# A layer of causal-masked attention and a routed expert network: two head pairs and two network units per step

## The chip, the cores and the metric

One core of a Trainium2 chip runs the whole program. Its engines work side by side and wait for one another by semaphores: TensorE (PE) multiplies matrices and writes the eight banks of PSUM, VectorE (DVE) and ScalarE (ACT) read PSUM and compute, GpSimd (POOL) computes in SBUF and issues the indirect transfers, SyncE (SP) issues the others. The metric is the device time of one execution in microseconds (us).

## The reference

The input is 32 sequences of 256 tokens with 128 features. Every token is normalised (layer norm); attention with 16 heads of 64 and a network of experts both start from the normalised tokens, and their results are added to the input.

```python
xn = _layernorm(x, axis=-1)
# attention
q = einsum('bld,hdk->bhlk', xn, Wq) + bq        # k and v alike
scores = einsum('bhqd,bhkd->bhqk', q, k) / sqrt(dk)
attn = softmax(scores + mask, axis=2)           # over the queries
out = einsum('bhqk,bhkd->bhqd', attn, v)
attn_out = heads(out) @ Wc + bc
# network: 8 routed experts, 2 chosen per token, and one shared expert
h = (xt @ w1[e].T + b1[e]) * (xt @ w3[e].T + b3[e])
a = min(h[::2], 7) * sigmoid(1.702 * min(h[::2], 7)) * (clip(h[1::2], -7, 7) + 1)
y = a @ w2[e].T + b2[e]                         # weighted by the gate's softmax
x = x + attn_out + routed + shared
```

## The kernel before, in words

**Steps.** The eight pairs of heads of a sequence are eight steps; the 32 sequences make 256 steps, and every engine's program is written out step by step in one fixed order. In step s, PE (`sequence`, L982) computes the scores of pair s (`scores`, L922), the attention values of pair s-1 (`values`, L946), the query and key projection of pair s+2 (`project_qk`, L908), in every second step the value projection of two pairs (`project_v`, L936), and the output projection of pair s-2 (`out_projection`, L962). A projection in fp32r is three matmuls (`three`, L794 to L796): the weights are split in a high and a low part, and so are the tokens. Scores and values are f32, two passes each; the two heads of a pair lie in the two halves of the array. The softmax runs over the queries, so its sums belong to keys, and VectorE scales the value rows by their inverse before the values (`scale_values`, L1251).

**Units.** The network's work is cut into units of 128 tokens of one expert. The shared expert has two units a sequence (steps 0 and 1, tokens from xT). After the routing, 144 tiles of 128 gathered token rows are the routed units, in steps 2 to 7 of sequences 7 to 30. A unit passes through the steps: gather (POOL), turn of the gathered rows on PE (`turn_xu`), split into high and low part (ScalarE and VectorE), first layer (`unit_in`, three matmuls of 512 columns into the bank p_h), bias and product on VectorE (`unit_product`, L1265: the addition hb, then the product hgl), clip, tanh on ScalarE, two more VectorE operations, turn (`unit_turn`, L891), copy (L732), second layer (`unit_out`, L904 and L905 into the bank p_t), weighting on ScalarE (`weigh`, L740, result yu), and an adding indirect transfer to memory (`add_tile`, L621).

**PSUM banks.** p_qk (queries and keys of a pair), p_v, p_s0 and p_s1 (scores of either head), p_o (values, and turned gathered rows), p_acc (output projection), p_h (first layer), p_t (turns and second layers).

**Early work.** Before the first step PE turns the shared expert's weights, and a first group of four token tiles. In the first 40 steps, between the attention's work: 15 more groups of four tiles are normalised on POOL (`normalise`, L391), turned (`turn_xn`), split, stored transposed, and multiplied with the gate's weights (`gate`); VectorE sums the two parts of the logits (`sum_logits`). Statistics for the normalisation run on VectorE (L1074, L1078). Eight experts' weights are turned and split. Two halves of the tokens are routed by some 50 small VectorE operations each, spread over the steps by `routing_stages`, and their slot lists scattered by POOL.

**The order of a step on PE** in the routed stage, in short:

```python
scores(b, s)
load_expert(u.r, u.j)
values(*pair_before(b, s, 1), u)
unit_turn(unit(b, s - 1), b, s)
unit_in(u, par)
project_qk(b, s + 2, par)
project_v(b, (s + 1) // 2, par)      # in odd steps
out_projection(*pair_before(b, s, 2))
turn_xu(nxt, b, s)
unit_out(out_u, b, s)
```

**What the values wait for:** `v_scaled` of their pair, `heads_ready` of the pair before (p_o must be read out), and `xuT_lo` of the unit of this step, whose turned rows also lay in p_o. ScalarE's step holds qk_evac (L700), the exponentials of both heads (L711, four, with an accumulator read after each), the copies of aT, heads (L720) and gathered rows (L724), tanh (L728) and the weighting.

## Time and profile before

| | us |
|---|---|
| median of 3 runs | 1244.62 (1243.55 to 1245.52) |
| the profiled execution, its own time | 1244.43 |
| its span, first to last instruction | 1242.7 |
| PE busy | 1140.0 (92%) |
| VectorE busy | 1004.4 (81%) |
| ScalarE busy | 926.4 (75%) |
| POOL busy | 631.5 (51%) |

The granted TensorE clock is 0.988 of full speed over the span. Matmuls overlap in the engine's pipeline, so a busy PE says little by itself: the time from the start of one matmul to the start of the next says what it costs. The span is that of the profiled execution; the time of an execution has a little more around it.

### The profile page before, as it was taken

What the parts mean: (1) busy time and instruction counts of PE and PEld (TensorE: products, weight loads), DVE (VectorE), ACT (ScalarE), POOL (GpSimd) and SP (SyncE); (2) the same over time, 40 slices, a digit from 0 to 9 for tenths busy, and PEclk for the clock granted to TensorE, in tenths of its full rate; (3) what the DMA queues carried; (4) which work ended last, traced back from release to release, by engine and by line L of the source; (5) the groups of instructions that cost most, each with busy time, mean ns of one, the idle gap of its engine ahead of it and who ended that gap; (6) DMA issues with size and microseconds to landing.
All of it is one profiled execution on the core that took longest, in us unless ns stands there. A gap on an engine that the chain in (4) does not pass through costs nothing.

```text
span 1242.7 us, 33213 instructions
## 1 busy us (share of the span) xinstructions
PE 1140.0 (92%) x9202; PEld 957.1 (77%) x9202; DVE 1004.4 (81%) x4430; ACT 926.4 (75%) x3571; POOL 631.5 (51%) x669
## 2 busy tenths in 40 slices
PE   1889798899999999999999999999999999999996
PEld 1778676677888888888888888888888888888884
DVE  5777977866888888888888888888888888888883
ACT  2777576577777877777877777877777877877875
POOL 1334287775577765445444454454454544454531
PEclk9999899899999999999999999999999999999999
DMA  9786431001122222222222222322222212222213
GB/s 218 208 261 203 112 99 36 15 18 19 29 35 28 31 36 38 33 36 29 35 35 36 34 35 27 99 37 36 33 36 27 37 31 34 34 37 27 35 20 79
DMA packets 93855, 71.13 MB, mean 57 GB/s; under 512 B 19959, under 2 KB 86974, under 8 KB 93406
## 3 DMA queue, kind: packets, MB, share of 16 engines
q0 software_dynamic: 38208, 23.38, 15.2%
q1 hardware_dynamic: 47150, 41.45, 11.3%
q10 hardware_dynamic: 8320, 4.19, 1.3%
q8 instruction: 81, 1.33, 0.4%
q14 instruction: 96, 0.79, 0.2%
HBM read 42.33 MB, written 35.03 MB: 62 GB/s over the span
## 4 chain that ended last, share of the span: by engine, by line
PE 70%; DVE 13%; issue 7%; ACT 5%; SPq 2%; POOL 1%; DMA 1%; DVEq 1%; POOLq 0%; ACTq 0%
PE p_s L930 13%; PE p_o L957 13%; PE p_acc L967 7%; PE p_qk L794 4%; PE p_qk L796 4%; PE p_qk L795 4%; PE p_t L891 4%; ACT probs L711 4%; PE p_h L794 3%; PE p_h L795 3%; PE p_h L796 3%; DVE masked_s L1234 3%; PE p_t L904 3%; PE p_v L796 2%; PE p_v L794 2%
## 5 line engine op out<-in xcount | busy, mean ns | idle before, releaser
L711 ACT ACTIVATE probs<-masked_s,neg_max 128x256 f32<-128x256 f32 (+1 forms) x1024 | 455.5, 447 | 169.4 <-DVE neg_max L1234 163.2
L1234 DVE CUSTOM_DVE_ANT_0 masked_s<-p_s,mask 128x256 f32<-128x256 f32 (+1 forms) x1024 | 305.4, 353 | 46.9 <-PE p_s L930 45.8
L621 POOL DMA_INDIRECT sum_dram<-yu,slot x144 | 229.1, 1591 | 203.0 <-ACT yu L740 160.6
L957 PE MATMUL p_o<-probs,vs 128*64 128x256 f32 (+1 forms) x2048 | 225.6, 340 | 55.1 <-DVE vs L1256 35.6
L606 POOL DMA_INDIRECT xu<-xn_dram,slot x144 | 150.0, 1042 | 223.7 <-PE p_o L859 122.8
L930 PE MATMUL p_s<-qk 64*128 64x256 f32 (+1 forms) x2048 | 237.6, 351 | 0.1
L957 PEld LDWEIGHTS p_o<-probs,vs 128*64 128x64 f32 x2048 | 132.0, 137 | 126.8 <-DVE vs L1256 78.1
L700 ACT ACTIVATE qk<-p_qk,bqk 128x256 f32<-128x256 f32 x512 | 212.8, 471 | 5.1 <-DMA bv_bb<-in_L_attn_bv 3.7
L930 PEld LDWEIGHTS p_s<-qk 64*128 64x128 f32 x2048 | 177.0, 186 | 34.7 <-issue 3.4
L1270 DVE TENSOR_TENSOR hb<-p_h,b 128x512 f32<-128x512 f32 x208 | 143.3, 689 | 68.7 <-PE p_h L796 68.3
L711 ACT ACTIVATION_READ_ACCUMULATOR probs<-masked_s,neg_max 128x1 f32 x1024 | 194.1, 190 | 0.0
L967 PE MATMUL p_acc<-wc,headsT 128*128 128x128 f32 x1024 | 157.1, 276 | 2.5 <-DVE yout L1297 1.6
L794 PE MATMUL p_qk<-xT,wqkv 128*128 128x256 f32 x512 | 150.4, 294 | 3.7 <-DVE xT L1353 2.0
L587 POOL DMA_INDIRECT slots_dram<-pairs,slot_row x128 | 126.1, 985 | 39.7 <-issue 37.8
L796 PE MATMUL p_qk<-xT,wqkv 128*128 128x256 f32 x512 | 144.9, 283 | 0.0
L795 PE MATMUL p_qk<-xT,wqkv 128*128 128x256 f32 x512 | 144.0, 281 | 0.0
L967 PEld LDWEIGHTS p_acc<-wc,headsT 128*128 128x128 f32 x1024 | 136.6, 192 | 4.3 <-issue 3.0
L728 ACT ACTIVATE th<-gmin 128x128 f32<-128x128 f32 x208 | 64.4, 309 | 91.7 <-DVE gmin L1276 91.7
L794 PEld LDWEIGHTS p_qk<-xT,wqkv 128*128 128x128 f32 x512 | 97.6, 191 | 20.0 <-issue 7.9
L1256 DVE TENSOR_TENSOR vs<-vb,rdenom 128x256 f32<-128x256 f32 x256 | 107.4, 420 | 2.3 <-DVE rdenom L1249 0.3
L795 PEld LDWEIGHTS p_qk<-xT,wqkv 128*128 128x128 f32 x512 | 97.6, 191 | 8.8
L391 POOL TENSOR_SCALAR xg<-xg,moments,rstd 128x128 f32<-128x128 f32 x60 | 50.0, 867 | 103.1 <-DMA xg<-in_L_attn_source 88.5
(154 smaller groups left out, 2378.7 us busy)
## 6 DMA issues: line engine op xcount, KB each, us to landing
xnT_dram<-xnT SPq DMA_DIRECT2D x32, 256.0 KB, 3.0
xT<-xnT_dram SPq DMA_DIRECT2D x30, 256.0 KB
xg<-in_L_attn_source SPq DMA_DIRECT2D x16, 256.0 KB, 3.8
xs<-in_L_attn_source ACTq DMA_DIRECT2D x8, 512.0 KB, 6.0
xn_dram<-xg SPq DMA_DIRECT2D x16, 256.0 KB, 3.9
sum_dram<-yout POOLq DMA_DIRECT2D x32, 128.0 KB
xu<-xn_dram,slot POOLq DMA_INDIRECT x144, 2.6
sum_dram<-yu,slot POOLq DMA_INDIRECT x144
```

Source lines behind the costliest of these rows:

```text
L606: pool.indirect_dma_start(out=xu[:, u.j % 2, :], out_offset=None, in_=xn_dram[:, :], in_offset=bass.IndirectOffsetOnAxis(ap=slot[:, u.j, 0 ...
L621: pool.indirect_dma_start(out=sum_dram[:, :], out_offset=bass.IndirectOffsetOnAxis(ap=slot[:, u.j, 0:1].bitcast(U32), axis=0), in_=yu[:, u ...
L700: ins = act.activation(qk[:, p % 2, j, :], p_qk[:, j * L:(j + 1) * L], ACT.Identity, bias=bqk[:, j, p:p + 1])
L711: ins = act.activation(probs[:, p % 2, hh, cols], masked_s[:, p % 2, hh, cols], ACT.Exp, bias=neg_max[:, p % 2, hh, kt:kt + 1], scale=-1.0 ...
L794: pe.matmul(dst, stat[0], mov[0], start=start, stop=False, **kw)
L795: pe.matmul(dst, stat[1], mov[0], start=False, stop=False, **kw)
L796: return pe.matmul(dst, stat[0], mov[1], start=False, stop=stop, **kw)
L930: ins = pe.matmul(p_s[hh][:, QOFF[kt]:QOFF[kt] + QCOLS[kt]], qk[rows, p % 2, 1, kt * P:(kt + 1) * P], qk[rows, p % 2, 0, kt * P:L], start= ...
L957: ins = pe.matmul(p_o[rows, kt * P:L], vs[:, p % 2, kt, rows], probs[:, p % 2, hh, QOFF[kt]:QOFF[kt] + QCOLS[kt]], start=(kt == 0), stop=( ...
L967: ins = pe.matmul(p_acc[:, tt * P:(tt + 1) * P], headsT[:, p % 2, tt * P:(tt + 1) * P], wc[:, p, :], start=(p == 0 and tt == 0), stop=Fals ...
L1234: ins = dve.tensor_tensor_reduce(out=masked_s[:, p % 2, hh, cols], in0=p_s[hh][:, cols], in1=mask[:, 0:QCOLS[kt]], scale=-SCALE, scalar=-M ...
L1270: dve.tensor_tensor(hb[:, :], p_h[:, :], b13[:, at], ALU.add).then_inc(h_biased, 1)
```

## The change

The step becomes a step of two pairs (a "duo" `k` of 128; four a sequence), with two units of the network: the shared expert's two in the first step of a sequence, two routed tiles in each of the other three.

- **Order.** PE's step is now: expert numbers, scores of both pairs, first layer of the first unit, query and key projections of both pairs of step k+1, values of step k-1, output projection of k-2, second layers of k-2, turns of the activations of k-1 and of the gathered rows of k+1, first layer of the second unit, value projection of k, and, early, gate, turn of the next group and counting.
- **Banks.** p_qk holds the first pair's queries and keys, and then the two second layers' outputs; p_v holds the second pair's queries and keys, and then the values; p_sa and p_sb the scores of the first 128 keys of either head, p_sk those of the second 128 keys of both; p_o the values of both pairs, then the turned activations and gathered rows; p_h also the groups' turns and the gate. p_t is gone.
- **Biases in the matmuls.** The normalised features of a token sum to zero, so one of the 128 is not needed. Row 127 of every first-layer, query, key, value and gate weight is subtracted from the others (by a matmul with `pivot` for queries, keys and values, on POOL in `fix_w13` for the experts), the feature 127 is set to 1, and the bias takes the freed row. The additions of bias (hb, vb, and the bias in ScalarE's qk_evac) and the transfers that spread the biases over the partitions are gone.
- **Product.** ScalarE copies the second half of the first layer (h3) to SBUF, and VectorE multiplies p_h with it. Clips, tanh and the later steps take both units in one instruction; so do the copies of activations and gathered rows.
- **Early work.** Groups are turned in the steps of `group_turns`; weights in `w13_turns`; the routing's stages stand at the end of VectorE's steps 9 to 14 and 22 to 27. POOL reads the slot numbers in place (the copy `slot` is gone).

The core of the diff (the older functions of the same names go):

```diff
-R_PER_SEQ = STEPS - 2
...
+D_PER_SEQ = DS - 1
...
+        group_turns = (0, 1, 2, 4, 5, 6, 8, 9, 10, 14, 16, 17, 18, 20, 21)
+        w13_turns = (2, 3, 6, 7, 10, 11, 14, 15)
...
+        max_at, first_at, second_at = (9, 22), (10, 23), (11, 24)
+        count_at, place_at, place_second_at = (12, 25), (13, 26), (14, 27)
...
+            def fix_w13(e):
+
+                n = 0 if e == E else e + 1
+                pool.wait_ge(raw_13_in[1 if e == E else e % 2], 32 if e == E else 32 * (e // 2 + 1 + e % 2))
+                pool.wait_ge(b13T_ready, 1)
+                w = w13_raw(e)
+                pool.tensor_tensor(w[:, :, :, 0:ROW], w[:, :, :, 0:ROW], w[:, :, :, ROW:P].to_broadcast([P, 2, 2, ROW]),
+                                   ALU.subtract).then_inc(raw_13_less, 1)
+                pool.wait_ge(raw_13_less, n + 1)
+                pool.tensor_copy(w[:, :, :, ROW], b13T[:, :, :, e]).then_inc(raw_13_fixed, 1)
...
+            def dstep(k):
+                g = group_at(k)
+                if g is not None:
+                    normalise(pool, g)
+                e = at(w13_turns, k + 1)
+                if e:
+                    fix_w13(e)
+                for i in range(2):
+                    if duo(k + 2).routed:
+                        gather(duo(k + 2), i)
+                    if duo(k - 3).routed:
+                        add_tile(duo(k - 3), i)
...
+            def dstep(k):
+                u = duo(k)
+                if duo(k - 3).routed:
+                    weigh(duo(k - 3))
+                if group_at(k - 1) is not None:
+                    split_xnT(group_at(k - 1))
+                if u.there:
+                    copy_h3(u, 0)
+                qk_evac(k + 1, 0)
+                qk_evac(k + 1, 1)
+                exps(k, 0)
+                heads_evac(k - 1)
...
+                exps(k, 1)
+                if duo(k + 1).routed:
+                    split_xu(duo(k + 1))
+                exps(k, 2)
+                if u.there:
+                    copy_h3(u, 1)
+                exps(k, 3)
+                if duo(k - 1).there:
+                    evac_aT(duo(k - 1), duo(k + 1))
...
+                if u.there:
+                    tanh(u)
...
+            def turn_xn(g, k):
+                bank = p_h if g else p_sk
+                pe.wait_ge(xn_done[g > 0], max(g, 1))
+                if g:
+                    pe.wait_ge(logits_ready, g)
+                    pe.wait_ge(hgl_done, units_to(k))
...
+                if x == 0:
+                    if k >= 1:
+                        pe.wait_ge(qk_ready, 2 * k - 1)
+                    u = duo(k - 4)
+                    if u.routed:
+                        pe.wait_ge(yu_ready, 2 * u.r + 2)
+                elif k >= 2:
+                    pe.wait_ge(v_scaled, k - 1)
...
+                first_keys(0, 0)
+                second_keys(0, 1)
+                second_keys(1, 1).then_inc(scores_second, 1)
+                first_keys(1, 0).then_inc(scores_first[0], 1)
+                first_keys(0, 1)
+                pe.wait_ge(scores_second, 2 * k + 1)
+                second_keys(0, 0)
+                first_keys(1, 1).then_inc(scores_first[1], 1)
+                second_keys(1, 0).then_inc(scores_second, 1)
...
+            def load_experts(u):
+                if u.r % RD == 0:
+                    pe.wait_ge(rt, RT_STEPS * (u.r // RD + 1))
+                for i in range(2):
+                    expert[u.r % 3, i] = pe.value_load(tile_expert[0:1, 2 * u.r + i:2 * u.r + i + 1], min_val=0, max_val=E - 1)
...
+            def dstep(k):
+                u = duo(k)
+                if u.routed:
+                    load_experts(u)
+                scores(k)
+                if u.there:
+                    unit_in(u, 0, k)
+                project_qk(k + 1, 0)
+                project_qk(k + 1, 1)
+                values(k - 1)
+                out_projection(k - 2)
+                if duo(k - 2).there:
+                    unit_out(duo(k - 2), k)
+                if duo(k - 1).there or duo(k + 1).routed or k in w13_turns or k in w2_turns:
+                    pe.wait_ge(heads_ready, k)
+                if duo(k - 1).there:
+                    unit_turn(duo(k - 1))
+                if duo(k + 1).routed:
+                    turn_xu(duo(k + 1))
+                if k in w13_turns:
+                    turn_w13(at(w13_turns, k), p_o)
+                if k in w2_turns:
+                    turn_w2(at(w2_turns, k))
+                if u.there:
+                    unit_in(u, 1, k)
+                if group_at(k - 1) is not None:
+                    gate(group_at(k - 1))
+                project_v(k)
+                if group_at(k) is not None:
+                    turn_xn(group_at(k), k)
...
+            def dstep(k):
+                u = duo(k)
+                mask_and_max(k, 0)
+                mask_and_max(k, 1)
+                if group_at(k - 1) is not None:
+                    split_xnT(group_at(k - 1))
+                if u.there:
+                    unit_product(u, 0)
+                mask_and_max(k, 2)
+                mask_and_max(k, 3)
+                if duo(k + 1).routed:
+                    split_xu(duo(k + 1))
+                if k > DS and k % DS == 1:
+                    finish(k // DS - 1)
+                if u.there:
+                    unit_product(u, 1)
+                    unit_clip(u)
+                invert_denom(k)
+                scale_values(k)
+                if u.there:
+                    unit_gate(u)
+                    unit_clip_linear(u)
+                    unit_linear(u)
+                if at(w13_turns, k) is not None:
+                    split_w13(at(w13_turns, k), p_o)
+                g = stats_at(k)
...
+                if group_at(k - 1) is not None:
+                    sum_logits(group_at(k - 1))
```

## Rows read from the trace of the kernel before

**Rows 1.** The page, 40 slices: PE's busy tenths and granted clock.
```profile
PE   1889798899999999999999999999999999999996
...
PEclk9999899899999999999999999999999999999999
```

**Rows 2.** Busy time by stage: window, length, engines, clock, DMA share.
```profile
core 0: us, PE busy (x) PEld busy (x) DVE busy (x) ACT busy (x) POOL busy (x), PEclk, DMA share, GB/s
0.00:34.56 34.56, 7.14 (x36) 6.13 (x36) 15.87 (x83) 8.19 (x16) 6.08 (x20) 1.00 0.94 210
34.56:303.60 269.04, 237.23 (x1919) 196.47 (x1918) 205.61 (x912) 184.92 (x682) 153.53 (x166) 0.96 0.39 110
303.60:1200.40 896.80, 865.35 (x7002) 730.49 (x7001) 761.51 (x3337) 708.87 (x2780) 464.75 (x480) 1.00 0.23 35
1200.40:1242.70 42.30, 30.32 (x251) 24.02 (x249) 21.40 (x101) 24.46 (x95) 7.15 (x5) 0.94 0.26 62
```

**Rows 3.** PE's waits, early stage (first row), routed stage: total, times, longest.
```profile
PE p_o L957 <- DVE vs L1256: 20.3, 27, 1.9
...
PE p_o L957 <- issue: 18.6, 50, 0.4
PE p_o L957 <- DVE vs L1256: 12.0, 23, 0.7
```

**Rows 4.** PE's timeline, one routed step: start, busy us, instruction.
```profile
705.20 0.92 PE L930 MATMUL p_s<-qk 64*128 64x256 f32 x8
706.05 0.87 PE L957 MATMUL p_o<-probs,vs 128*64 128x256 f32 x8
706.85 0.33 PE L891 MATMUL p_t<-ident,act_a 128*128 128x128 f32 x1
706.94 0.48 PE L794 MATMUL p_h<-w,xuT 128*128 x1
...
707.72 0.28 PE L794 MATMUL p_qk<-xT,wqkv 128*128 128x256 f32 x1
...
708.42 0.61 PE L967 MATMUL p_acc<-wc,headsT 128*128 128x128 f32 x4
708.87 0.27 PE L859 MATMUL p_o<-ident,xu 128*128 128x128 f32 x1
708.97 0.39 PE L904 MATMUL p_t<-w2T,aT 128*128 x2
...
709.35 0.49 PE L930 MATMUL p_s<-qk 64*128 64x256 f32 x2
```

**Rows 5.** PE's timeline, a routed step with a wait before its values.
```profile
699.86 0.92 PE L930 MATMUL p_s<-qk 64*128 64x256 f32 x8
701.18 0.44 PE L957 MATMUL p_o<-probs,vs 128*64 128x256 f32 x2 [0.40 <-issue]
```

**Rows 6.** ScalarE by line and shape: busy us, mean ns, idle before.
```profile
L711 ACT ACTIVATE probs<-masked_s,neg_max 128x256 f32<-128x256 f32 x512 | 258.7, 505 | 169.4 <-DVE neg_max L1234 163.2 <-PE p_o L957 4.8 <-issue 1.5
...
L711 ACT ACTIVATE probs<-masked_s,neg_max 128x128 f32<-128x128 f32 x512 | 199.3, 389 | 0.0
...
L720 ACT ACTIVATE headsT<-p_o 128x256 f32<-128x256 f32 x256 | 93.9, 367 | 1.8 <-PE p_o L957 1.6
...
L740 ACT ACTIVATE yu<-p_t,slot 128x128 f32<-128x128 f32 x144 | 51.9, 360 | 4.2 <-PE p_t L905 2.5 <-DMA sum_dram<-yu,slot 0.6
...
L695 ACT ACTIVATE xnT<-p_t 128x512 fp32r<-128x512 f32 x16 | 9.5, 595 | 12.9 <-PE p_t L831 12.9
```

**Rows 7.** VectorE by line and shape: bias addition, product, statistics.
```profile
L1270 DVE TENSOR_TENSOR hb<-p_h,b 128x512 f32<-128x512 f32 x208 | 143.3, 689 | 68.7 <-PE p_h L796 68.3
...
L1272 DVE TENSOR_TENSOR hgl<-hb 128x256 f32<-128x256 f32 x208 | 88.5, 426 | 7.1
...
L1074 DVE BATCH_NORM_STATS2 stats<-xs 128x6 f32<-128x128 f32 x64 | 13.1, 276 | 0.0
```

**Rows 8.** POOL, the same view: the normalisation of 128 columns.
```profile
L391 POOL TENSOR_SCALAR xg<-xg,moments,rstd 128x128 f32<-128x128 f32 x60 | 50.0, 867 | 103.1 <-DMA xg<-in_L_attn_source 88.5 <-DVE rstd L1089 14.6
```

More of the change, by code:

```diff
@@ L654, in _ @@
+            for k in range(LAST + 3):
+                dstep(k)
         @block.scalar
@@ L815, in _ @@
+            ins.then_inc(bias13_turned, 1)
+            for i in range(3):
+                pe.wait_ge(raw_qkv_in[i], 16)
+                if i == 2:
+                    pe.wait_ge(qkv_lo, 1)
+                for k, bank in enumerate(qkv_banks[i]):
+                    ins = pe.matmul(bank[:, :], pivot[:, :], raw[:, i, 512 * k:512 * (k + 1)], start=True, stop=True)
+                ins.then_inc(qkv_turned, 1)
+            turn_w13(E, p_sa)
             pe.wait_ge(first_raw_in, 32)
+            pe.wait_ge(gate_fixed, 1)
@@ new lines, in project_v @@
+            def project_v(k):
+                if k >= LAST:
+                    return
+                b, d = divmod(k, DS)
+                if k + 1 < LAST:
+                    pe.wait_ge(qk_ready, 2 * (k + 1) + 2)
+                else:
+                    pe.wait_ge(v_scaled, k)
+                cols = slice(d * 2 * P, (d + 1) * 2 * P)
+                for kt in range(KT):
+                    dst = p_v[:, kt * 2 * P:(kt + 1) * 2 * P]
+                    ins = three(dst, [xT[b % 2][:, part, kt * P:(kt + 1) * P] for part in range(2)],
+                                [w[:, 2, cols] for w in wqkv], start=True, stop=True)
+                ins.then_inc(v_proj, 1)
@@ L1033, in _ @@
-            turn_xn(0, 0, 0)
+                    for i in range(2):
+                        ins = pe.matmul(p_acc[:, i * P:(i + 1) * P], aT[:, u.n % 2, i, :], w2T[:, E * P:], start=False, stop=False,
+                                        skip_group_check=True)
+                    ins.then_inc(out_done, 1)
+                    return
+                if k + 1 < LAST:
+                    pe.wait_ge(qk_ready, 2 * (k + 1) + 1)
+                where = [bass.ds(expert[u.r % 3, i] * P, P) for i in range(2)]
```

1030 lines of the change are left out of this document (450 added, 580 removed).

## The prediction

> **What bounds the kernel now.** I read the slices of the span first [rows 1]: TensorE (PE) is at 9 tenths in nearly every slice after the first quarter, and its granted clock is 9 tenths or more but for two early slices at 8. Then the stages, cut at the first scores matmul of steps 0, 56 and 248 (the printed starts of those matmuls) [rows 2]: 34.56 us before the first step, 269.04 for the 56 early steps (sequences 0 to 6, with the weights' turns, the gate and the routing in them), 896.80 for the 192 routed steps, 42.30 for the last sequence and the tail. The routed stage is 72% of the span, so it is priced first. There a step is 896.80 / 192 = 4.67 us and a sequence 37.37.
>
> One step without a value projection, from its scores to the next scores [rows 4], goes in slots (start to next start): scores 0.85, values 0.80, turn of the activations 0.09, first layer of a unit 0.78, query and key projection 0.70, output projection 0.45, turn of the gathered rows 0.10, second layer 0.38: 4.15 in all, and PE never pauses. The value projection, in every second step, is six matmuls of the shape of the query projection, 0.70. Eight steps are 8 x 4.15 + 4 x 0.70 = 36.0, so a sequence loses about 1.4 us to waits, 33 us over the stage. The table of waits puts 18.6 + 12.0 us of it on one place, the values behind the scores [rows 3]; [rows 5] show one such wait, 1.32 from scores to values where 0.85 is the slot. That is what the change can win in the routed stage, besides shorter slots. The early stage is looser: the same slots without routed units (8 x 2.80 + 4 x 0.70 = 25.2 us of pairs and 2 x 1.25 of shared units in a sequence, 194 for seven) and some 25 us of turns and gates (15 groups of 12 matmuls and ten turns of four, 0.11 each) make 219 of its 269, so 50 are waits, 20.3 of them again the values on the scaled values [rows 3].
>
> **The change part by part.** The program's order becomes 128 steps of two pairs and two units. On PE a routed step holds 2 x 0.78 of first layers, 2 x 0.70 of query and key, 0.70 of values' projection, 0.90 of output projection, 0.76 of second layers, 0.18 and 0.20 of turns: 5.70 us, nothing removed. Scores and values are the two slots that can shrink. The output projection's four passes of 128 columns take 0.45, 0.11 each; a pair's scores are, for each head, two passes of 256 and two of 128, so 0.66 if both heads run side by side, and the slot is 0.85 [rows 4]: 0.19 lies around it, 0.14 around the values. Run once for two pairs instead of twice, the slots are between 1.51 and 1.70, and between 1.46 and 1.60. I take 1.60 and 1.50, so 8.80 us a step, with 8.67 and 9.00 as ends. The Trainium skill, TensorEngine Tiling (Array Packing), Key Properties, says that a change of tiling mode drains the engine. By that rule the 0.19 and 0.14 are drains and the sum would be 8.67; no row here shows the drain by itself.
>
> The wait that stood behind the scores goes: first layer and both projections now run between scores(k) and values(k-1), 2.2 us of cover, and these values need a softmax that began a step earlier. What is late next is ScalarE. The biases move into the matmuls (a constant row), so VectorE loses the hb addition (0.689 a unit) and the vb addition of the same width; what it keeps, eight masks, two products of 0.426 [rows 7], one wide scaling and the wide clips, is some 6 us of 8.8, hidden. ScalarE gets two copies of h3 a step and wider evacuations. By mean durations [rows 6]: eight exponentials 4 x 0.505 + 4 x 0.389 = 3.58, three 512-wide copies 3 x 0.595, h3 2 x 0.367, the gathered rows, the activations and tanh some 0.37 each, the weighted outputs 2 x 0.360: 7.9 us of 8.8. It fits, but one loop goes through it. The second layers now write into p_qk, so the next query projection waits for the weighted outputs (yu), and behind that wait stands all of PE. From there: projections 1.40, values 1.50, output projection 0.90, second layers 0.76, both turns 0.38 on PE (4.94), then on ScalarE the gathered rows 0.37, two short exponentials 0.78, h3 0.37, two more 0.78, the activations 0.37, tanh 0.37, two weighted outputs 0.72 (3.76): 8.70 and two handovers. That is as long as PE's own 8.80. I take 8.85 a step: 96 x 8.85 = 850, 47 us less than 896.80. Ends: 832 at 8.67, 883 at 9.20.
>
> Two expert numbers are read ahead of the scores instead of one behind them; what hides this is the queue of matmuls that PE still has to run, 0.7 of value projection, and I put 0 to 0.3 a step into the ends. POOL loses the slot copies, keeps 144 gathers and 144 additions; two additions now stand in one step, in order, but it has room (busy 464.75 us of the 896.80 [rows 2]). SP loses the broadcast of the biases and moves past nothing that PE waits for there.
>
> **The early stage** is where the change costs. A group's turn (turn_xn) waits for the sum of the logits of the group before, since both use p_h. Before, an own step lay between; now, in nine steps (1, 2, 5, 6, 9, 10, 17, 18, 21), gate and next turn stand in the same step, and the sum stands on VectorE behind the scaling of that step's values, so behind its whole softmax. Such a step drains: scores 1.6, both projections to 3.0, evacuations to 3.7, exponentials 3.58 and the heads' copy 0.6 to 7.9, scaling 0.69 (the width of hb [rows 7]) and the sum to 9.1, the turn 0.5: 9.6 us where PE has some 7.4. Steps 2, 6 and 10 add a weight split (0.85), steps 1 and 2 eight statistics of 0.276 and their means before it (2.3): 9 steps, 94 us. The five steps with a shared unit and a turn wait for the second product: 10.5, 52 us. Routing adds on VectorE 6 to 8 us behind each of eight steps, in operations of 256 columns like the product's 0.426 [rows 7], where the two pairs' slack takes about half: nine steps of 10, 90 us. Five others at 7.4: 37 us. Together 273; with some of it at the lower clock, as now (0.96 in this stage [rows 2]), 280 against 269, ends 250 and 300. POOL has a new subtraction per expert of four times the width of the normalisation (0.867 [rows 8]), one step ahead of its turn: at most 3.5 us each, hidden but for the first.
>
> **Start and tail.** The first expert's weights, POOL's fix of them (0.9 to 3.5) and the pivot matmuls come before the first turn: 34.56 becomes 37.5 (35 to 40). The tail ends with two pairs' softmax instead of one, but the last sequence has fewer waits: 42.3 becomes 40.3 (39 to 43).
>
> **Sum.** 37.5 + 280 + 850 + 40.3 = 1207.8, and the profiled execution took 1244.43 for a span of 1242.7, so 1.7 around it: 1209.5. That execution lies 0.2 below the median of the three runs, 1244.62, which is nothing.
>
> **The rivals.** (a) The early waits close as the routed ones do: the logits' sum comes early enough, because PE is behind anyway. Then the early stage is near its 219 plus some 25, 245, and the total 1174. For it: VectorE is at 205.61 of 269.04 now [rows 2] and loses its additions. Against it: the order inside the step is fixed, the sum stands last. Chance 0.15. (b) The loop over p_qk is longer than PE's work. It decides from 9.2 us a step on, where the 35 us that the sum saves over all are spent on 96 steps (0.365 each); at 9.4 the total is 1262, slower. For it: the loop's 8.70 counts no handover, and it holds some ten operations that could each add 0.05 to 0.1. Against it: ScalarE's means come to 7.9, so a late start is made up within the 0.9 left of a step, and of the loop only operations that really follow one another count. Chance 0.13. (c) The scores lose their overlap, since lengths beside one another now differ and the second keys of both heads share one bank: the pieces one after another are 2 x 1.32 + 0.19 = 2.8 instead of 1.6, 128 x 1.2 = 154 us, 1363. The Trainium skill, TensorEngine Tiling (Array Packing), Restrictions and Gotchas (Gotcha 1), says that two row tiles can't write one bank at once, which speaks against this layout. A wait in the middle of the scores keeps them apart, with 256-wide work of the other head before it. Chance 0.03. (d) The early drains let the clock fall more often: 35 us more, 1245, no change. Chance 0.09. (e) Only the order changes and the freed slots turn into the same wait elsewhere (value loads, turn of the gathered rows): the routed stage at 9.1, 1233. Chance 0.08.
>
> **How the numbers follow.** The forecast's own case, 1185 to 1235, has 0.52. Range 1165 to 1262: it leaves out part of (a), part of (b) and (c). A measurement of this kernel tells about 0.2% from no change, 2.5 us. Faster by more: 0.52 + 0.15 + 0.08 + a third of (d), 0.78. Slower: 0.13 + 0.03 and part of (d), 0.17. Within: 0.05.
>
> **What would show it.** Right: the interval between first scores of two steps in the routed stage 8.7 to 9.0, no idle time ahead of the values, at most 0.1 ahead of p_qk; early steps with a turn behind a gate near 10 us, with PE waiting for logits; 36 to 39 us before the first scores. Wrong: PE idle at p_qk released by yu (rival b); a scores slot over 1.8 (c); early steps below 8.5 (a); a granted clock under 0.93 in the early stage (d).

## The result and the profile after

The changed kernel takes 1249.69 us (median of 5 runs, 1249.06 to 1252.94) where the kernel before took 1244.62 in runs beside it: ratio 1.0051 [1.0036, 1.0066]. It is slower by some 5 to 6 us, where the forecast was 1209, with 0.17 for slower.

The page after (PE's busy tenths and granted clock, 40 slices), which answers to [rows 1]:

```profile
PE   4777988897899999999999999999999999999996
...
PEclk9788988998999999999999999999999999999998
```

The clock, at 9 tenths in eight of the first ten slices before, is at 7 or 8 tenths in six of them now. Then the stages (window, length, the five engines' busy time, clock, DMA share, GB/s), cut at the first scores of steps 0, 28 and 124, as in [rows 2]:

```profile
0.00:31.69 31.69, 13.43 (x44) 8.46 (x44) 17.84 (x90) 7.95 (x17) 9.26 (x30) 0.90 1.05 244
31.69:325.65 293.96, 240.12 (x1902) 205.82 (x1901) 167.23 (x777) 171.35 (x587) 110.53 (x159) 0.91 0.32 90
325.65:1203.62 877.97, 852.33 (x6994) 724.37 (x6994) 536.45 (x2405) 677.31 (x2426) 454.98 (x366) 1.00 0.23 35
1203.62:1247.60 43.98, 32.48 (x279) 27.28 (x278) 17.69 (x87) 24.45 (x92) 11.97 (x8) 0.92 0.30 64
```

| stage | before [rows 2] | forecast | after |
|---|---|---|---|
| start | 34.56 | 37.5 (35 to 40) | 31.69 |
| early | 269.04 | 280 (250 to 300) | 293.96 |
| routed | 896.80 | 850 (832 to 883) | 877.97 |
| last sequence and tail | 42.30 | 40.3 (39 to 43) | 43.98 |

So the routed stage won 19 us of the 47 that were forecast, and the early stage lost 25 instead of 11. The waits of PE after (total us, times, longest), first of the early stage, then of the routed one, answer to [rows 3]:

```profile
PE p_h L794 <- issue: 21.7, 9, 5.0
PE p_h L794 <- DVE hgl L1244: 7.6, 5, 4.0
PE p_o L756 <- ACT headsT L665: 7.1, 3, 4.3
...
PE p_qk L748 <- ACT yu L693: 19.0, 46, 0.7
PE p_o L956 <- DMA xu<-xn_dram,slots: 5.1, 6, 1.2
```

L794 is a group's turn. Nine times, 21.7 us in all, it waits where the program makes it wait for the sum of the logits (the profile names no releaser; experiment 1 shows that it is this sum). The two rows below it are the same turn behind a shared unit's product, and the turn of an expert's weights behind the copy of the heads. The values no longer wait in the routed stage; instead the query projection into p_qk (L748) waits for the weighted outputs, 46 times.

PE's timeline of one routed step after (start, busy us, instruction, idle time before it with its releaser), which answers to [rows 4, 5]:

```profile
704.90 0.48 PE L847 MATMUL p_sa<-qk 64*128 64x256 f32 x1
...
706.41 0.50 PE L748 MATMUL p_h<-w,xuT 128*128 x1
...
707.77 0.36 PE L748 MATMUL p_qk<-xT,wqkv 128*128 128x256 f32 x1 [0.40 <-ACT yu L693]
...
708.55 0.29 PE L748 MATMUL p_v<-xT,wqkv 128*128 128x256 f32 x1
...
709.35 1.52 PE L902 MATMUL p_o<-probs,vs 128*64 128x256 f32 x16
710.80 1.16 PE L916 MATMUL p_acc<-wc,headsT 128*128 128x128 f32 x8
711.80 0.61 PE L971 MATMUL p_qk<-w2T,aT 128*128 x4
...
712.42 0.41 PE L949 MATMUL p_o<-ident,act_a 128*128 128x128 f32 x2
712.66 0.38 PE L956 MATMUL p_o<-ident,xu 128*128 128x128 f32 x2
712.80 0.48 PE L748 MATMUL p_h<-w,xuT 128*128 x1
...
713.58 0.28 PE L748 MATMUL p_v<-wqkv,xT 128*128 128x256 f32 x1
...
714.38 0.48 PE L847 MATMUL p_sa<-qk 64*128 64x256 f32 x1
```

Read as slots, start to next start: scores 1.51, first layer 0.80 (in this step 1.36, with the wait), queries and keys 0.78 and 0.80, values 1.45, output projection 1.00, second layers 0.62, turns 0.38, first layer 0.78, value projection 0.80. The step is 9.48 long. The four steps of a sequence are 8.85, 9.49, 9.28 and 8.64 us, 36.25 together (37.37 before); only sequences 14 to 16 are clearly longer, 38.3 to 38.8. The mean step of the stage is 9.15.

What holds the weighted outputs is on ScalarE. Its timeline in the same step, and its wait in the routed stage from sequence 17 on (total, times, longest):

```profile
713.84 0.38 ACT L670 ACTIVATE xuT<-p_o 128x256 fp32r<-128x256 f32 x1 [1.26 <-PE p_h L750]
...
716.50 0.62 ACT L693 ACTIVATE yu<-p_qk,slots 128x128 f32<-128x128 f32 x2
716.99 0.39 ACT L674 ACTIVATE h<-p_h 128x256 f32<-128x256 f32 x1
```

```profile
ACT xuT L670 <- PE p_h L750: 50.1, 42, 1.3
```

PE turns the gathered rows at 712.66 and starts its next work, the second first layer, at 712.80. But ScalarE copies the rows (xuT) at 713.84 only, released by the last matmul of that first layer (L750). The line ahead of the copy (L669) waits for it: there is one buffer xuT, and that first layer still reads this step's rows in it. In the kernel before xuT had a half for each of two successive units (`u.q`); now the two units of one step take both halves, so that nothing is left for the next step.

### The profile page after: what moved, and what is told of

Same layout as the page of the kernel before. It is cut to its first block and busy times, and to the rows that moved or that the text cites. A ratio compares the mean times of both kernels' runs of the same rounds, so it can differ in the third digit from the quotient of the medians.

```text
span 1247.6 us, 29208 instructions
## 1 busy us (share of the span) xinstructions
PE 1138.4 (91%) x9216; PEld 965.9 (77%) x9216; DVE 739.2 (59%) x3358; ACT 881.1 (71%) x3118; POOL 586.7 (47%) x562
## 5 line engine op out<-in xcount | busy, mean ns | idle before, releaser
L558 POOL DMA_INDIRECT sum_dram<-yu,slots x144 | 230.7, 1602 | 301.1 <-DMA sum_dram<-yu,slots 155.3
L852 PE MATMUL p_sk<-qk 64*128 64x128 f32 x1024 | 176.6, 295 | 0.0
L545 POOL DMA_INDIRECT xu<-xn_dram,slots x144 | 143.8, 998 | 62.0 <-issue 39.6
L847 PE MATMUL p_sa<-qk 64*128 64x256 f32 x512 | 152.9, 421 | 3.8 <-DVE neg_max L1215 3.8
L852 PEld LDWEIGHTS p_sk<-qk 64*128 64x128 f32 x1024 | 150.2, 196 | 6.2
L847 PE MATMUL p_sb<-qk 64*128 64x256 f32 x512 | 139.0, 394 | 0.0
L1215 DVE CUSTOM_DVE_ANT_0 masked_s<-p_sk,mask 128x128 f32<-128x128 f32 x512 | 117.1, 285 | 0.0
L1215 DVE CUSTOM_DVE_ANT_0 masked_s<-p_sa,mask 128x256 f32<-128x256 f32 x256 | 97.6, 419 | 21.1 <-PE p_sa L847 20.7
L748 PE MATMUL p_qk<-xT,wqkv 128*128 128x256 f32 x256 | 79.5, 311 | 21.4 <-ACT yu L693 19.2
L1215 DVE CUSTOM_DVE_ANT_0 masked_s<-p_sb,mask 128x256 f32<-128x256 f32 x256 | 97.8, 420 | 0.3
```

What stands on the lines that cost most here:

```text
L545: pool.indirect_dma_start(out=xu[:, u.r % 2, i, :], out_offset=None, in_=xn_dram[:, :], in_offset=bass.IndirectOffsetOnAxis(ap=slots[:, t, ...
L558: pool.indirect_dma_start(out=sum_dram[:, :], out_offset=bass.IndirectOffsetOnAxis(ap=slots[:, 2 * u.r + i, 0:1].bitcast(U32), axis=0), in ...
L748: pe.matmul(dst, stat[0], mov[0], start=start, stop=False, **kw)
L847: return pe.matmul(p_s[hh][:, x * L:(x + 1) * L], qk[rows, x, 1, 0:P], qk[rows, x, 0, :], start=True, stop=True, skip_group_check=True)
L852: return pe.matmul(p_sk[:, (2 * hh + x) * P:(2 * hh + x + 1) * P], qk[rows, x, 1, P:L], qk[rows, x, 0, P:L], start=True, stop=True, skip_g ...
L1215: ins = dve.tensor_tensor_reduce(out=masked_s[:, x, hh, cols], in0=scores, in1=mask[:, 0:QCOLS[kt]], scale=-SCALE, scalar=-MASKED, op0=ALU ...
```

## The experiments

All ratios are to the kernel before in runs beside each, with their 95% intervals; "the changed kernel" is 1249.69, ratio 1.0051.

**1. The sum of the logits ahead of the softmax's end.** The early stage first, since it lost most.

```diff
                 unit_clip(u)
+                if group_at(k - 1) is not None:
+                    sum_logits(group_at(k - 1))
                 invert_denom(k)
                 scale_values(k)
 ...
-                if group_at(k - 1) is not None:
-                    sum_logits(group_at(k - 1))
```

> VectorE sums the logits of the group before it inverts the denominators and scales the values, no longer at the end of its step. Theory (the turn of a group waits for the sum, and the sum stands behind the softmax, the scaling and the statistics of its step): PE's idle time before the group turns in steps 1, 2, 5, 6, 9, 10, 17, 18 and 21, 21.7 us in the profile after, falls to under 6; steps 9, 17 and 21 go from 9.65 to 7.7 to 8.5 us; the early stage (step 0 to 28) from 294 to 270 to 282, the total from 1249.7 to about 1230. Rival (the step is bound by ScalarE's exponentials, whatever the turn waits for): steps stay over 9.2, the total within 4 us of 1249.7.

Measured: 1216.34 us, ratio 0.9794 [0.9754, 0.9834]. The early stage of this kernel, in the same columns as above:

```profile
31.79:294.50 262.71, 230.47 (x1902) 198.78 (x1901) 167.28 (x777) 171.13 (x587) 109.97 (x158) 0.94 0.35 100
```

The stage falls from 293.96 to 262.71, nearly all of the 33 us of the total, and under the 269.04 of before; that is more than was expected. Steps 9 and 17 go from 9.65 to 7.93, steps 1, 2, 5 and 6 from 14.70, 14.72, 14.68, 12.01 to 8.98, 8.59, 9.01, 10.42, and the granted clock of steps 2 to 10, 0.83 to 0.88 in steps 2 to 6 of the changed kernel, is 1.00. L794's 21.7 us are gone. One line of VectorE's order, with the lower clock that came with its waits, had cost more than the change lost.

**2. What the sum stood behind.** The sum right behind the scaling, ahead of the gate, the weights' splits and the statistics:

```diff
                 invert_denom(k)
                 scale_values(k)
+                if group_at(k - 1) is not None:
+                    sum_logits(group_at(k - 1))
```

> The changed kernel with the sum of the logits right behind the scaling of the values, ahead of gate, splits and statistics. It tells the two things apart that the sum stood behind. Prediction's reason (the softmax and the scaling): steps 9 and 17, which have no statistics, stay 9.65, and steps 1, 2, 5, 6 fall only by their splits and statistics, 1.5 to 2.5 us each, 1238 to 1244 in all. Rival: nearly all of the 33 us that moving it ahead of the softmax gave come from statistics and splits: 1218 to 1225.

Measured: 1239.31 us, ratio 0.9953 [0.9936, 0.9971]. Steps 9 and 17 stay at 9.64, steps 1, 2 and 6 are 12.02, 11.10 and 11.79, step 5 is 14.25. So the prediction's reason is the larger one: softmax and scaling are what the sum chiefly waits for, and splits and statistics add 3 us or so in steps 1 and 2. Step 5 has no splits or statistics of its own and stays long. ScalarE's timeline of it in the changed kernel shows the larger part of why, and VectorE's another:

```profile
102.92 1.28 ACT L612 ACT_TABLE_LOAD   x1
104.22 0.24 ACT L612 ACTIVATE rstd<-rstd 128x40 f32<-128x40 f32 x1
104.47 1.28 ACT L654 ACT_TABLE_LOAD   x1
105.77 0.51 ACT L654 ACTIVATE probs<-masked_s,neg_max 128x256 f32<-128x256 f32 x1
```

```profile
99.58 0.65 DVE L1056 BATCH_NORM_AGGREGATE moments<-stats 128x2 f32<-128x6 f32 x8
...
100.45 0.42 DVE L1215 CUSTOM_DVE_ANT_0 masked_s<-p_sa,mask 128x256 f32<-128x256 f32 x1
```

The second square root of the layer norm (`take_root(1)`) stands between the exponentials of that step and brings two table loads, 2.9 us in which no exponential runs; and the sum stood behind the exponentials. The statistics of step 4 run on into step 5 on VectorE, so its first mask starts 4.1 us after its scores (96.36) where step 9 has 1.5, and its exponentials start 1.2 us later than there. Together that is 4.0 of the 5.0 us by which step 5 is longer than step 9.

**3. The clock by itself.** Eight further matmuls of 512 columns ahead of the groups' turns of steps 0 to 6, into a free bank, so that PE is busy where it waited (their results are not used). It asks what the lower clock costs these steps.

```diff
                 if g:
+                    if k <= 6:
+                        pe.wait_ge(masked, 4 * k + 4)
+                        for _ in range(8):
+                            pe.matmul(p_sa[:, :], ones[:, :], wqkv[0][:, 0, 0:512], start=True, stop=True, ...)
                     pe.wait_ge(logits_ready, g)
```

> Before a group turn in steps 0 to 6, PE runs eight extra 512-column matmuls into a scores bank that has been read, so that it works while it waits for the logits; their result is overwritten. Theory (steps 0 to 6 are 16 us longer than worked out, because PE's clock is at its lower level in part of them, 0.73 to 0.88 granted, and it falls there because PE idles): the granted clock of steps 0 to 6 rises to 0.95 or more, and the seven steps go from 91.4 to 76 to 86 us, the total falls by 5 to 15. Rival (these steps are bound by the softmax, the statistics and the transfers beside them, and the clock costs nothing): the seven steps change by less than 3 us, whatever the clock does.

Measured: 1248.86 us, ratio 1.0033 [1.0017, 1.0048], no difference from the changed kernel that the intervals tell. The window of steps 0 to 6 (29.92 to 113.50 here, 31.69 to 123.06 in the changed kernel; the second line is the changed kernel's):

```profile
29.92:113.50 83.58, 70.75 (x523) 59.43 (x522) 44.16 (x239) 47.57 (x155) 15.04 (x38) 0.94 0.51 160
```

```profile
31.69:123.06 91.37, 67.69 (x476) 57.52 (x475) 44.45 (x239) 47.41 (x155) 13.27 (x32) 0.83 0.45 141
```

With more work on PE these steps are 7.8 us shorter, at a clock of 0.94 instead of 0.83. Of this 1.9 us are step 0 (10.67 instead of 12.59, at 0.94 instead of 0.77), and the kernel of experiment 5, which has none of these matmuls, shows the same 10.67 at 0.95, so they are not the matmuls' doing. The lower clock is worth some 6 us in steps 1 to 6, far from the 35 of rival (d). The total did not keep them: the clock is 0.85, 0.84 and 0.77 in steps 18, 22 and 26 (1.00, 1.00 and 0.95 in the changed kernel), which together are 4.5 us longer, and sequences 12 to 16 grew longer too (the routed stage is 881.57).

**4. The weighted outputs one step earlier.** ScalarE weighs the outputs of step k-2 ahead of the last exponentials of step k, instead of those of k-3 at the start of k.

```diff
-                if duo(k - 3).routed:
-                    weigh(duo(k - 3))
 ...
+                if duo(k - 2).routed:
+                    weigh(duo(k - 2))
                 exps(k, 3)
```

> ScalarE weighs the second layers' outputs (yu) in the step in which PE made them, ahead of its last exponentials, no longer at the start of the next step. Theory (in the routed stage PE waits at the query projection for yu, which stands last in a loop through ScalarE): the waits at p_qk, 19.0 us by the table and about 0.57 in each of two steps of a sequence, go; a routed sequence falls from 36.25 to 34.9 to 35.1 us, the stage from 878 to about 848, the total to about 1220. Rival (ScalarE has no room, and what it does later holds up something else, the next h3 or the evacuations): a new wait of about the same length at the first or second layer, the total within 5 us of 1249.7.

Measured: 1236.80 us, ratio 0.9942 [0.9923, 0.9960]. The wait of p_qk on yu is gone from PE's table. Steps are 8.85, 9.11, 8.91, 8.64, a sequence 35.50. Not all of it came: 0.5 us a sequence stayed, now ahead of the second projection, whose bank p_v still holds values that VectorE has not scaled (the slots of the two projections are 0.85 and 0.91 instead of 0.71 and 0.80, and the weight load of the second is released by the scaled values vs, 46 times in the routed stage). Sequences 12 to 16 are 36.3 to 37.4 (experiment 8), and the routed stage is 861.15.

**5. The second first layer ahead of the turns.** The last part of the change undone. I then took the loop over p_qk for one through the turns, so what stands ahead of them should lengthen it.

```diff
                 values(k - 1)
+                if u.there:
+                    unit_in(u, 1, k)
                 out_projection(k - 2)
 ...
-                if u.there:
-                    unit_in(u, 1, k)
```

> The changed kernel with its last part undone: the second first-layer matmul group ahead of the out-projection and the turns instead of behind them. Loop theory: the turns, and behind them everything on ScalarE up to the weighted outputs, start 0.8 us later, so the loop over p_qk is 0.8 longer; the two steps of a sequence that wait on it (9.49 and 9.28) grow to 10.0 to 10.3 and a third may begin to wait: sequence 37.6 to 38.6, routed stage 32 to 56 us longer, 1275 to 1300 in all; shared early steps gain 1 to 4 us. Rival: PE's own work bounds the routed step and the order inside it does not matter: sequence 36.0 to 36.6, 1243 to 1255.

Measured: 1252.30 us, ratio 1.0077 [1.0061, 1.0092]; a sequence is 36.31. The theory failed: the place of this group makes no difference in the routed stage. ScalarE's wait in this kernel, from sequence 17 on, says why:

```profile
ACT xuT L670 <- PE p_o L956: 47.6, 42, 1.2
```

The copy now waits for the turn itself (L956), as long as it had waited for the first layer: whichever of the two comes last releases it, and both kernels have the same work ahead of that point. So the 0.78 us of the first layer should have been in the loop all along, by the one buffer xuT.

**6. Two buffers for the turned rows.** That is a forecast which can be tried: give xuT two buffers, used in turn, and the wait refers to the first layers of one step earlier. (To make room the raw biases of the first layers share a scratch buffer.)

```diff
-        xuT = [sb(f"xuT{part}", [P, 2, P], F32R) for part in range(2)]
+        xuT = [sb(f"xuT{part}", [P, 2, 2, P], F32R) for part in range(2)]
 ...
-                act.wait_ge(h_done, 2 * u.n)
 ...
+                act.wait_ge(h_done, 2 * (u.n - 1))
 ...
```

> The changed kernel with two buffers for the turned gathered rows (xuT) instead of one, and ScalarE's wait ahead of their copy on the first layers of one unit earlier; to make room, the raw biases of the first layer share a scratch buffer. Theory, mended by the run with the second first layer moved ahead: the loop over p_qk also holds the second first-layer group (0.78 us), since ScalarE copies the next rows into the one buffer that this group still reads, and waits for it whichever of the two stands first. With two buffers the loop is 9.49 - 0.78 = 8.71, under PE's own 8.85: steps 8.85, 8.85, 8.65, 8.64, sequence 35.0 (34.9 to 35.3), routed stage 24 to 30 us shorter, 1220 to 1230 in all (sequences 14 to 16 may stay longer by POOL's lag). Rival: the loop runs through ScalarE's own queue and not through this wait: sequence 36.0 to 36.3, 1246 to 1253.

Measured: 1235.89 us, ratio 0.9928 [0.9905, 0.9950]. Every undisturbed sequence has steps of 8.85, 8.86, 8.64 and 8.64, together 34.99: the forecast of the step to 0.01 us, and of PE's waits on ScalarE one is left, of 0.6 us. The total missed its range by 6 us, for another reason, below. PE's wait in the routed stage, and ScalarE's from sequence 17 on:

```profile
PE p_o L956 <- DMA xu<-xn_dram,slots: 14.3, 9, 2.0
```

```profile
ACT xuT L670 <- PE p_o L956: 18.1, 42, 0.5
```

Sequences 11 to 16 are 36.6 to 40.6 long, 21 us over 34.99 in all, since a faster step meets POOL's lag earlier (experiment 8); with that lag removed as well they are 34.99 (experiment 11).

**7. Two buffers, and the second first layer ahead of the turns:** both edits together.

> Two buffers for the turned gathered rows, and the second first-layer group ahead of the out-projection and the turns, as in the run before without the buffers. Theory: with two buffers the copy waits for the turn alone, so what stands ahead of the turn is in the loop again: 8.71 + 0.8 = 9.5, sequence 36.0 to 36.4, 1245 to 1256, that is 20 to 28 us over the kernel with two buffers alone. Rival: the place of the group does not matter with two buffers either: within 6 us of that kernel.

Measured: 1253.25 us, ratio 1.0075 [1.0047, 1.0104]; a sequence is 36.31 again, 1.3 over experiment 6. With two buffers the order of turns and first layer does decide, and the change's order is the right one. It could win nothing in the changed kernel, where the buffer's wait stood in its place.

**8. POOL's queue.** PE waits for gathered rows in sequences 14 to 16 alone. POOL by line, its additions (count, busy us, mean ns, idle before and what ended it), of the kernel before and then of the changed one:

```profile
L621 POOL DMA_INDIRECT sum_dram<-yu,slot x144 | 229.1, 1591 | 203.0 <-ACT yu L740 160.6 <-issue 31.0 <-DMA sum_dram<-yu,slot 11.0
```

```profile
L558 POOL DMA_INDIRECT sum_dram<-yu,slots x144 | 230.7, 1602 | 301.1 <-DMA sum_dram<-yu,slots 155.3 <-ACT yu L693 139.3 <-issue 6.5
```

By the program an addition waits until the one before has landed. Before, the units came one by one and only 11.0 us of POOL's time went into that; with two units a step it is 155.3. In the sequences that also scatter the slots of the second half of the tokens (7 to 16), POOL's own round is longer than PE's: from the first addition of a sequence to that of the next it takes 37.3 to 39.2 us in sequences 8 to 13, where PE still takes 36.3 to 36.5. Rows of it are these, the same place in its program, one sequence apart, in POOL's timeline (the changed kernel):

```profile
582.95 1.24 POOL L534 DMA_INDIRECT slots_dram<-pairs,slot_row  x1 [0.30 <-issue]
...
598.87 1.59 POOL L558 DMA_INDIRECT sum_dram<-yu,slots  x1 [1.22 <-DMA sum_dram<-yu,slots]
...
621.93 1.04 POOL L534 DMA_INDIRECT slots_dram<-pairs,slot_row  x1 [0.31 <-issue]
```

38.98 us, against the undisturbed 36.25 on PE: the lag grows until the gathers come late. The edit spreads the seven scatters of a sequence as 2, 2, 2, 1 over its steps (instead of 0, 1, 1, 5) and puts them between the second gather and the second addition, where POOL waited.

> POOL issues the second half's scatters two in a step, between the second gather and the second addition, no longer five in one step behind everything. Theory (POOL falls behind from sequence 7 to 16, because the second addition of a step waits for the landing of the first and five scatters stand ahead of the next gathers; in sequences 14 to 16 PE then waits for gathered rows, 5.1 us by the table): sequences 14 to 16 fall from 38.3 to 38.75 to 36.3 to 36.6 us, the total by 5 to 7 us to 1243 to 1245. Rival (the memory, not POOL's order, delays the gathers there): sequences 14 to 16 stay over 37.5, the total within 2 us.

Measured: 1242.80 us, ratio 0.9983 [0.9967, 0.9998]. All sequences from 8 on are 36.25, 14 to 16 with them, and the routed stage is 870.65. POOL's wait for landed additions in it falls from 145.0 us to:

```profile
POOL sum_dram L558 <- DMA sum_dram<-yu,slots: 85.2, 48, 6.7
```

**9. Three causes together** (experiments 1, 4 and 8).

> The changed kernel with three edits together: the sum of the logits ahead of the inverted denominators, the weighting of the outputs one step earlier, and the scatters of the second half spread over the steps between gathers and additions. Theory: three separate causes (early queue on VectorE, loop through p_qk and ScalarE, lag of POOL's queue), so that the gains add: alone they were 33.4, 12.9 and 6.9 us below the changed kernel's 1249.7, together 53, 1197 (1190 to 1204), and the routed sequences 35.5 all through, 14 to 16 with them: 852 for the stage; early stage 263 to 266. Rival: two of them hide the same wait: 1205 to 1217.

Measured: 1194.48 us, ratio 0.9600 [0.9580, 0.9619]. The gains add: routed stage 853.12, early stage 263.47, all sequences from 8 on 35.5.

**10. The routing's stages inside the wait for the exponentials:** choosing and placing moved on VectorE from the end of their steps to the place ahead of `invert_denom`, on top of experiment 9.

```diff
+                for h in range(HALVES):
+                    if k == first_at[h]:
+                        gate_softmax(h)
+                        choose_first(h)
+                    ...
                 invert_denom(k)
                 scale_values(k)
```

> The same with the routing's choosing and placing moved on VectorE from the end of its step to the place ahead of the inverted denominators, where VectorE waits for the exponentials. Theory: the steps after a routing stage (11, 12, 14, 24, 25, 27, 28) are long because the next step's masks stand behind 4 to 6 us of choosing; by the rows VectorE waits there 0.7 to 5 us a step ahead of the denominators, so 1 to 2.5 us of each stage hide: early stage 8 to 16 us shorter than in the kernel beside it. Rival: VectorE is full in these steps (10 to 13.8 us busy of 12 to 13.4), and moving the work only delays the scaled values instead of the next masks: within 4 us of the kernel beside it, either way.

Measured: 1186.42 us, ratio 0.9529 [0.9514, 0.9545], 8 us below the kernel beside it; the early stage is 257.36, 6.1 shorter, between the two expectations. The wait moved more than it went; PE's wait in this early stage:

```profile
PE p_v L749 <- DVE vs L1234: 18.8, 7, 4.7
```

A stage of 5 to 7 us (the first choice in step 10 runs from 132.78 to 139.94) does not fit a wait of some 3, and what is left over makes the scaled values late.

**11. Two xuT buffers on top of it** (experiments 1, 4, 8, 10 and 6).

> The three edits and the routing's earlier place together (1186.4) with two buffers for the turned gathered rows on top. There PE no longer waits for the weighted outputs, but the second projection for the scaled values (sequence 35.5). Theory: the short exponentials stand behind the copy of the gathered rows on ScalarE, so they and the scaled values come up to 0.8 us earlier and the last wait goes: sequence 35.0, routed stage 842 to 844, 1172 to 1180 in all. Rival: the scaled values are late for another reason (VectorE's order): 1184 to 1188.

Measured: 1174.18 us, ratio 0.9418 [0.9396, 0.9440]. The routed stage:

```profile
290.31:1128.46 838.15, 838.15 (x6995) 726.75 (x6994) 535.09 (x2397) 680.10 (x2421) 454.63 (x364) 1.00 0.23 37
```

PE is busy all through it; 23 sequences are 34.99 (the first routed one is 33.46).

**12. Each routing stage cut in two,** six operations ahead of `invert_denom` and the rest at the end of the step:

```diff
+                routing = stage(k)
+                for _ in range(6):
+                    next(routing, None)
                 invert_denom(k)
                 scale_values(k)
 ...
+                for _ in routing:
+                    pass
```

> The kernel beside it, with each routing stage cut in two: six operations ahead of the inverted denominators, the rest at the end of the step as before. Theory: there are two waits of VectorE in such a step, of some 3 us each, and a stage of 5 to 7 us fits neither alone: with half in each, the waits of the second projection on the scaled values (18.8 us in seven steps with the whole stage ahead) fall to 5 or less and the next masks are late by half as much as before: early stage 6 to 14 us shorter than in the kernel beside it. Rival: what one place gains the other loses: within 4 us.

Measured: 1169.77 us, ratio 0.9389 [0.9369, 0.9409]. The early stage is 250.82 against 258.58, so 7.8 shorter, and PE's wait for the scaled values, 18.8 us in experiment 10, is 3.1. This kernel beats both: 6.1% under the kernel before, 80 us under the changed one.

## Why the prediction was wrong

The total is 40 us over the forecast: 28 of it in the routed stage, 14 in the early stage, 4 in the tail, less 6 at the start.

**What was right.** The scores took 1.51 and the values 1.45, the lower ends: the scores, run once instead of twice, kept one 0.19 around their passes and the values one 0.14, and the unequal lengths of the two heads overlap fully (rival c is out). By the Trainium skill, TensorEngine Tiling (Array Packing), Key Properties, a change of the tiling mode drains the engine; the two slots agree with one such drain each, though no row shows a drain by itself. The output projection came to 1.00, and the second projection and the value projection to 0.80 each, 0.10 more than I put each at, and the second layers to 0.62, 0.14 less. PE's own work is 34.99 / 4 = 8.75 us a step (experiment 6), and 8.80 was taken. The early steps with a turn behind a gate drain as described, and where nothing else stands in them they were met: 9.65 measured, 9.6 worked out.

**The failed step of the routed stage** is the loop: "From there: projections 1.40, values 1.50, output projection 0.90, second layers 0.76, both turns 0.38 on PE (4.94), then on ScalarE the gathered rows 0.37 ...". It went from the turn straight to the copy and left out the second first layer, 0.78, which the copy waits for because xuT has one buffer. From the timelines: PE 5.03 from p_qk's first matmul (707.77) to the end of the turns, first layer 0.78, 0.26 until the copy starts, 3.27 on ScalarE to the last weighted output (713.84 to some 717.1), 0.15 until PE goes on: 9.49, the length of the step. It is rival (b)'s mechanism, and its sign is there (PE idle at p_qk, released by yu), at rival (e)'s 9.1 a step: 9.49 and 9.28 in two of four steps, 9.06 as the mean of an undisturbed sequence. ScalarE's total was less than was taken (677.31 / 96 = 7.1 us a step, 7.9 taken), which is no help against a loop. The lines that would have told it are in the diff, where the buffer loses its parity:

```diff
             def split_xu(u):
                 act.wait_ge(xuT_done, u.r + 1)
-                act.activation(xuT[0][:, u.q, :], p_o[:, L:L + P], ACT.Copy).then_inc(xuT_hi, 1)
+                act.wait_ge(h_done, 2 * u.n)
+                act.activation(xuT[0][:, :, :].rearrange("p i d -> p (i d)"), p_o[:, L:2 * L], ACT.Copy).then_inc(xuT_hi, 1)
```

The stage missed 850 by 28 us. Over 34.99 a sequence, 23 sequences at 1.26 make 29 us, the sequences 14 to 16 some 7 more, and the first routed one 1.8 (its wait is for masks that VectorE does late behind the routing, not for the loop). Against them stands that PE's step is 0.10 below the 8.85 taken (96 of them, 10 us).

**A second failed step:** "two additions now stand in one step, in order, but it has room". Busy time was the wrong measure: the additions wait for one another's landing, 155.3 us instead of 11.0. It cost 7 us (experiment 8), and up to 21 behind a faster step (experiment 6).

**The tail** is 43.98 instead of 40.3. Six additions stand in it one behind the other, until 1229.2, but it does not end on them: POOL then stands idle until VectorE has the sum of the last sequence, which PE's last values hold up.

```profile
1234.52 2.83 PE L902 MATMUL p_o<-probs,vs 128*64 128x256 f32 x16 [2.54 <-DVE vs L1233]
...
1240.10 1.21 POOL L564 DMA_DIRECT2D sum_dram<-yout  x1 [8.44 <-DVE yout L1272]
```

These values take 2.83 us instead of 1.52, at a granted clock of 0.71 (1234.50 to 1239.40). But in experiment 11 the clock is 1.00 around them, and the tail is 43.74 all the same. So the clock alone does not explain the miss; what does stays open.

**The early stage** was 294.0 where the working had 273 and the forecast 280. By its own groups: nine steps with a turn behind a gate 105.3 (94), five shared steps 55.2 (52), nine routing steps 94.8 (90), five others 38.7 (37). Of the 21 us over the working, 11 are in steps 1, 2, 5 and 6: 56.1 instead of 44.7. The statistics were sized right there (2.2 us from the first to the sum in step 1). Left out were, in step 5, the two table loads, 2.9 us, and the statistics of step 4 that run on into it, 1.2. And the working took the full clock, where it is 0.73 to 0.88 in these four steps; that is worth some 6 us over steps 1 to 6 (experiment 3), and 7 had been added for the whole stage. In five of the routing steps the clock is 0.77 to 0.88 too; what that costs was not tried. The early stage's clock of 0.91 is under the 0.93 that was named as the sign of rival (d), but what the clock costs is not (d)'s 35. The direction was right and the cost too small; and what was taken for the price of the change was the order of one VectorE line, 33 us (experiment 1). Rival (a), that the sum comes early enough, is what that experiment makes true, though with 262.7 and not the 245 of (a).

**Start.** 31.7 instead of 37.5. POOL's fix of an expert's weights was bounded by 0.9 and 3.5; its subtraction takes 1.03. The start is also 3 us below the old one, and the sentence that the dropped broadcast of the biases "moves past nothing that PE waits for there" was wrong. In the kernel before, ScalarE's first copy of queries and keys waited for the last of these transfers, and PE's next projection (32.87) for that copy:

```profile
31.98 0.84 ACT L700 ACTIVATE qk<-p_qk,bqk 128x256 f32<-128x256 f32 x2 [3.73 <-DMA bv_bb<-in_L_attn_bv]
```

The projection that it copies was done at 30.51, so up to 1.5 of the 3 us may come from there (an estimate); the rest was not tried. No reason of the prediction gave these 6 us: by luck they made its miss smaller.

## What to carry to other kernels

When work is doubled up per step, list each buffer that thereby loses its parity, and put what still reads it into every loop that writes it: here one wait of that kind was worth 1.26 us in each of 23 sequences, and no busy share showed it. On an in-order engine, place the small operation that a neighbour waits for (a sum of 0.22 us) ahead of the engine's own long waits, and cut long work to the size of the waits it is to fill. A queue of transfers that wait for one another's landing is judged by its round time against the step, not by its busy time.

## What the runs showed of the hardware

- POOL's normalisation is 867 ns for 128 columns with subtract and multiply [rows 8] and 497 ns for 127 columns with add and multiply:

```profile
L339 POOL TENSOR_SCALAR xg<-xg,moments,rstd 128x127 f32<-128x127 f32 x60 | 27.8, 497 | 0.0
L512 POOL TENSOR_TENSOR raw<-raw 128x508 f32<-128x508 f32 x9 | 9.3, 1031 | 41.6 <-DMA raw<-in_L_ffn_w 25.7 <-DMA raw<-in_L_ffn_sw 15.9
```

  Which of the two differences does it was not tried. The subtraction of 508 columns beside it takes 1.03 us.
- A change of ScalarE's function between exponentials and back costs 2.87 us in all (experiment 2), from 102.90, the end of the work before, to 105.77: the two loads of 1.28, the root of 0.24 between them, and 0.07 beside them. The Trainium skill, ScalarE: Activation LUTs, What ACT_TABLE_LOAD costs, gives the same 1283 ns for a load, but with a drain some 2.66 us for each switch, which would make 5.3 here; the timeline shows no such drain, and the measurement decides.
